# A prelude in another order: the router's columns of x in four places, a sort in smaller pieces, row moments at the end of a body

**Profile.** How to read it: one execution, slowest core, us unless ns; L and a number is a source line. 1 busy time by engine, 2 the same in 40 slices (tenths; PEclk the granted TensorE clock), 3 DMA queues, 4 the chain that set the end, 5 groups by cost and what they waited for, 6 DMA issues and landing times.

```text
span 760.7 us, 23528 instructions
## 1 busy us (share of the span) xinstructions
PE 729.6 (96%) x6923; PEld 667.0 (88%) x6923; DVE 559.6 (74%) x1312; ACT 546.8 (72%) x1639; POOL 497.0 (65%) x902
## 2 busy tenths in 40 slices
PE   5698999999999999999999999999999999999996
PEld 3477889898888999899999999899999999999985
DVE  5659898888888887875555554877777777878766
ACT  4587788888888887765666666777777777777663
POOL 1213447777777877447777775567777777776675
PEclk9899999999999999999999999999999999999999
DMA  6767436444444433332222221233333333333332
GB/s 255 247 168 189 108 88 177 127 124 123 112 111 111 116 85 86 89 92 72 72 70 70 70 73 44 71 91 96 91 96 103 101 94 99 95 96 103 83 102 66
DMA packets 105175, 81.12 MB, mean 107 GB/s; under 512 B 10024, under 2 KB 95261, under 8 KB 104611
## 3 DMA queue, kind: packets, MB, share of 16 engines
q1 hardware_dynamic: 101027, 71.97, 34.6%
q0 software_dynamic: 4096, 8.53, 4.2%
HBM read 45.67 MB, written 34.80 MB: 106 GB/s over the span
## 4 chain that ended last, share of the span: by engine, by line
PE 76%; DVE 9%; DMA 8%; ACT 3%; issue 3%; SPq 1%; DVEq 0%; ACTq 0%
PE acc L729 17%; PE arg L795 8%; PE misc L595 7%; PE misc L597 6%; PE misc L596 6%; PE arg L701 6%; PE sc L595 5%; PE sc L596 4%; PE sc L597 4%; PE acc L811 4%; PE misc L811 4%; DMA values_by_level<-p 4%; DMA val<-gates_by_part 4%; ACT expo L956 2%; DVE att L1192 2%
## 5 line engine op out<-in xcount | busy, mean ns | idle before, releaser
L956 ACT ACTIVATE expo<-arg,negG 128x128 f32<-128x128 f32 x768 | 209.0, 385 | 51.0 <-PE arg L701 48.1
L729 PE MATMUL acc<-u,att 128*128 128x128 f32 x1536 | 190.4, 277 | 0.1
L729 PEld LDWEIGHTS acc<-u,att 128*128 128x128 f32 x1536 | 180.2, 192 | 0.6 <-ACT logit L907 0.4
L1192 DVE TENSOR_TENSOR att<-sc,expo 128x512 f32<-128x512 f32 x192 | 123.2, 683 | 13.2 <-ACT expo L956 9.3
L1028 ACT ACTIVATE att<-arg,b1t 128x128 f32<-128x128 f32 x284 | 81.1, 369 | 56.5 <-PE arg L795 56.5
L866 ACT CAST z_p<-misc 128x512 fp32r<-128x512 f32 x128 | 75.2, 587 | 52.1 <-PE misc L597 44.8
L1145 DVE TENSOR_TENSOR z_p<-misc,z_p 128x512 fp32r<-128x512 f32 x128 | 85.2, 684 | 19.1 <-ACT z_p L866 18.7
L1473 POOL TENSOR_TENSOR idle<-idle 1x1 f32<-1x1 f32 x192 | 38.0, 198 | 86.6 <-ACT rstd L874 42.1
L595 PE MATMUL sc<-z_p,xT_p 128*128 128x512 f32 x192 | 81.2, 423 | 0.1
L701 PEld LDWEIGHTS arg<-val,level 117*128 117x128 f16 x2144 | 65.8, 96 | 14.4 <-issue 12.7
L595 PE MATMUL misc<-xT_p,m_p 128*128 128x256 f32 x256 | 77.3, 302 | 0.7 <-DVE z_p L1145 0.6
(11 more groups left out here) (170 smaller groups left out, 1659.9 us busy)
## 6 DMA issues: line engine op xcount, KB each, us to landing
values_by_level<-p SPq DMA_DIRECT2D x64, 217.7 KB
val<-values_by_level SPq DMA_DIRECT2D x64, 217.7 KB
rows_by_slot<-rowst SPq DMA_DIRECT2D x4, 1188.0 KB, 7.2
xs<-rows_by_slot SPq DMA_DIRECT2D x71, 66.0 KB, 1.9
y_by_slot<-got SPq DMA_DIRECT2D x71, 64.0 KB, 1.5
out<-base SPq DMA_DIRECT2D x32, 128.0 KB, 1.9
w<-in_xT SPq DMA_DIRECT2D x2, 1024.0 KB, 8.3
wstage<-in_w SPq DMA_DIRECT2D x1, 2048.0 KB, 9.6
```

The source lines that it names most:

```text
L729: mm = nc.tensor.matmul(acc[:, qt, :], att[:, n, h, :], u[:, ks, h * D:(h + 1) * D], start=(h == 0 and n < 2), stop=(h == H - 1 and n != 1))
L956: ins = nc.scalar.activation(expo[:, m, h, :].rearrange("p (a c) -> p a c", a=2), arg[:, :, h, :], ACT.Exp, bias=negG[:, k, ks, h:h + 1])
L1192: nc.vector.tensor_tensor(att[:, n, 4 * half:4 * half + 4, :], sc[:, half], expo[:, m, 4 * half:4 * half + 4, :], ALU.mult).then_inc(mult_ ...
```

**Old kernel.**

| | us |
|---|---|
| median of 3 runs (lowest to highest) | 759.71 (758.67 to 760.94) |
| the profiled execution | 762.86 |
| its span in the trace | 760.7 |
| PE busy, share of the span | 729.6, 96% |
| DVE busy | 559.6, 74% |
| ACT busy | 546.8, 72% |
| POOL busy | 497.0, 65% |

**Computes.**

```python
xn = layernorm(x)                               # 32 x 256 x 128
# attention, per batch and head (8 heads of 128)
q, k, v = xn @ Wq.T, xn @ Wk.T, xn @ Wv.T
G = cumsum(-softplus(xn @ Wg.T + bg))           # over the 256 rows
lam = softplus(xn @ Wdl.T + Lparam)             # 12 levels
A = (q @ k.T) / sqrt(128) * exp(G[t] - G[s]) * lam[t, level(t - s)]    # s <= t
att = layernorm((A @ v) @ Wo.T + xn) * ln_g + ln_b
# experts
rn = xn * rsqrt(mean(xn * xn) + 1e-6) * rms_w
logits = rn @ gate_w.T                          # 8 experts
e = argmax(logits); s = max(softmax(logits))
ffn = (silu(rn @ W1[e] + b1[e]) @ W2[e] + b2[e]) * s
out = x + att + ffn
```

**Modification.**

- The four router quarters of x's columns: quarter 0 now late in the prelude, 1 in the first body, 2 and 3 in bodies 1 and 2; the loads of the columns are moved accordingly, and the attention weights are loaded in two halves.
- The gate's mean is subtracted after the moments of x's first rows. GpSimd clears p2 and makes the first gate parts, which VectorE did; ScalarE issues three small loads.
- The first body has functions of its own on PE, ACT and DVE; batch 1's logarithms and first u copies are made ahead of it.
- The sort starts later and in smaller pieces (bodies 2 to 6). The rows are sent from body 7 on, eight a body, straight from where they stand, with no copy.
- The moments of x's rows are made one body earlier; from body 2 on they stand at the body's end on DVE.
- More bodies are written out rather than looped.

```diff
+FIRST_BESIDE = ["U0", "U1", "GT", "U2", "U3", "Z0", "Z1", "T", "Z2", "Z3", "DL"]
...
-SENDS, SENT0 = 6, 4
+SENDS, SENT0, ZEROS = 8, 7, 4
+TURNED = 4
 SEND_END = SENT0 - (-NT // SENDS)
-X_TILES = ((0, EARLY), (EARLY, FIRST), (FIRST, 28), (28, NT))
+X_TILES = ((0, EARLY), (EARLY, READY), (READY, 20), (20, 32), (32, 48), (48, NT))
+X_PART = {first: c for c, (first, _) in enumerate(X_TILES)}
...
+            for k in range(2):
+                sp.dma_start(wstage[:, 2 * k:2 * k + 2], a["w4"][2 * k:2 * k + 2].rearrange("k p d -> p k d")).then_inc(wstage_in[k], 16)
             columns(0)
-            sp.dma_start(wstage[:], a["w4"].rearrange("k p d -> p k d")).then_inc(wstage_in, 16)
-            columns(1)
...
-            sp.wait_ge(mn_full, 4)
             tiles(1)
-            columns(2)
-            columns(3)
+            columns(1)
             tiles(2)
-            for dst, name in ((kP, "c_kP"), (tileid, "c_tile"), (lng, "lng"), (lnb, "lnb")):
-                sp.dma_start(flat(dst), a[name]).then_inc(w_in, 16)
-            for dst, name in ((before, "c_before"), (allones, "c_all"), (eid, "c_eid")):
-                sp.dma_start(flat(dst), a[name].bitcast(BF16)).then_inc(w_in, 16)
+            for dst, name in ((lng, "lng"), (lnb, "lnb")):
+                sp.dma_start(flat(dst), a[name]).then_inc(lng_in, 16)
...
             value_rows(1)
+            sp.wait_ge(mn_full, 4)
+            columns(2)
+            columns(3)
             tiles(3)
+            for dst, name in ((kP, "c_kP"), (tileid, "c_tile")):
+                sp.dma_start(flat(dst), a[name]).then_inc(w_in, 16)
+            for dst, name in ((before, "c_before"), (allones, "c_all"), (eid, "c_eid")):
+                sp.dma_start(flat(dst), a[name].bitcast(BF16)).then_inc(w_in, 16)
             sp.wait_ge(zero_set, 1)
             zero_rows(0)
             body(1, 0, 1, False, False)
             body(2, 1, 0, False, False)
+            tiles(4)
             body(3, 1, 1, False, False)
+            tiles(5)
...
-                    if n == 0 and first:
-                        pe.wait_ge(logit_out, 4)
+                    if n == 0 and isinstance(b, int) and b < 3:
+                        pe.wait_ge(logit_out, b + 2)
...
+            def first_body():
+
+                scores(0, 0, 0, True, (0,))
+                r_u(0, 0, (0,))
+                scores(0, 0, 0, True, (1,))
+                r_u(0, 0, (1,))
+                pe.wait_ge(level_in, 32)
+                arguments(0, 0, 0, True)
+                r_gt(0, 1)
+                r_u(0, 0, (2, 3))
+                arguments(0, 0, 1, True)
+                scores(0, 0, 1, True)
+                router(1)
+                arguments(0, 0, 2, True)
+                turn_logits(1)
+                weigh(0, 0, True, range(H // 2))
+                scores(0, 0, 2, True)
+                r_z(0, 1, (0, 1))
+                r_turn(0, "T", 2)
+                weigh(0, 0, True, range(H // 2, H))
+                r_z(0, 1, (2, 3))
+                r_logits(0, "DL", 0, "T")
+                weigh(0, 1, True)
...
+                if quarter:
+                    pe.wait_ge(ln_step, 4 * b - 3)
+                    router(b + 1)
...
+                if quarter:
+                    turn_logits(b + 1)
...
             gate_mean()
-            router(0)
             r_turn(None, "T0", 0)
             r_logits(None, "DL0", 0, "T0")
-            turn_logits(0)
-            mn_products()
-            router(1)
+            mn_products(0)
+            mn_products(1)
+            mn_products(2)
             pe.wait_ge(mn_used, 1)
             r_z(None, 0, (0, 1))
+            mn_products(3)
+            pe.wait_ge(gate_ready, 1)
             r_turn(None, "T1", 1)
+            router(0)
             pe.wait_ge(mn_used, 2)
             r_z(None, 0, (2, 3))
             r_gt(None, 0)
-            turn_logits(1)
             r_logits(None, "DL1", 1, "T1")
-            pe.wait_ge(level_in, 32)
+            turn_logits(0)
             pe.wait_ge(mn_used, 4)
-            body(0, 0, first=True)
-            for b in range(1, 4):
+            first_body()
+            for b in range(1, TURNED + 2):
...
+            for dst, name in ((gate[:, 0:E], "gate"), (rmsw[:], "rmsw")):
+                act.dma_start(dst, a[name]).then_inc(gate_in, 16)
+            act.dma_start(zbias[:], a["zbias"]).then_inc(wlog_in, 16)
...
+            def first_body():
+                exps(0, 0, 0, True)
+                value_high(1)
+                u_out(0, 3)
+                exps(0, 0, 1, True)
+                logitsT_out(1)
+                deviations(1, EARLY, READY - EARLY)
+                logits_out(1)
+                exps(0, 0, 2, True)
+                act.wait_ge(rstd_done, 2)
+                act.wait_ge(shift_step, 4)
+                normal_rows(EARLY, READY - EARLY)
+                z_out(0, (0, 1))
+                turn(0, "T", 0)
+                z_out(0, (2, 3))
+                logits(0, "DL")
+                deviations(2, READY, FIRST - READY)
+                rms(0, 0, EARLY)
+                rms(1, EARLY, READY - EARLY)
+                rms(2, READY, FIRST - READY)
+                rows(0)
...
+                if quarter:
+                    logitsT_out(b + 1)
+                exps(b, k, 1, False)
+                if quarter:
+                    logits_out(b + 1)
...
             softlog(None, "DL0", 0)
+            weights_high(0)
             loglam(0)
             value_high(0)
+            weights_high(1)
+            weights_high(2)
+            z_out(None, (0, 1))
+            weights_high(3)
+            turn(None, "T1", 1)
+            logitsT_out(0)
+            z_out(None, (2, 3))
+            logits(None, "DL1")
             logits_out(0)
-            weights_high()
-            z_out(None, (0, 1))
-            logitsT_out(1)
-            turn(None, "T1", 1)
-            z_out(None, (2, 3))
-            logits_out(1)
-            logits(None, "DL1")
-            body(0, 0, first=True, early=True)
-            body(1, 1, early=True)
-            with act.Fori(1, STATS // 2) as i:
+            softlog(None, "DL1", 1)
+            u_out(0, 1)
+            loglam(1)
+            first_body()
...
+            def first_body():
+                softplus_scan(1)
+                gates_out(0, 1)
+                u_out(0, 2)
+                products(0, 0, 0, True)
+                parts(1)
+                dve.wait_ge(x_in[1], 16)
+                row_stats(1, EARLY, READY - EARLY)
+                products(0, 0, 1, True)
+                dve.wait_ge(x_in[2], 16)
+                row_stats(2, READY, FIRST - READY)
+                z_out(0, (0, 1))
+                products(0, 0, 2, True)
+                turn(0, "T", 0)
+                z_out(0, (2, 3))
+                minus_abs(2)
+                row_stats(3, FIRST, STEP)
+
+            def moments_of_rows(b):
+                part = X_PART.get(FIRST + STEP * b) if isinstance(b, int) else None
+                if part is not None:
+                    dve.wait_ge(x_in[part], 16)
+                row_stats(b + 3, FIRST + STEP * b, STEP)
...
-                if stats and not first:
-                    if isinstance(b, int) and b == 3:
-                        dve.wait_ge(x_in[3], 16)
-                    row_stats(b + 2, FIRST + STEP * b, STEP)
+                if stats and not late:
+                    moments_of_rows(b)
...
+                if stats and late:
+                    moments_of_rows(b)
                 next(sorting, None)
...
-                yield
-                yield
+                for _ in range(4):
+                    yield
                 dve.wait_ge(w_in, W_IN)
                 dve.wait_ge(logit_out, 4)
                 then(nc.vector.tensor_reduce(top, te(logit[:]), AX_X, ALU.max))
+                yield
...
-            centre_gate()
             dve.wait_ge(x_in[0], 16)
             row_stats(0, 0, EARLY)
             split_weights()
+            centre_gate()
             turn(None, "T0", 0)
             minus_abs(0)
             softplus_scan(0)
-            first_gate_parts()
+            weights_low(0)
             parts(0, True)
-            weights_low()
+            weights_low(1)
+            weights_low(2)
             z_out(None, (0, 1))
+            weights_low(3)
             turn(None, "T1", 1)
             z_out(None, (2, 3))
             gates_out(None, 0)
             minus_abs(1)
+            u_out(0, 0)
             sorting, scoring = sort(), scores_of_experts()
-            body(0, 0, first=True, stats=True, sorting=sorting)
-            body(1, 1, stats=True, sorting=sorting)
-            body(2, 0, stats=True, sorting=sorting)
-            body(3, 1, stats=True, sorting=sorting)
-            with dve.Fori(2, STATS // 2) as i:
+            first_body()
+            for b in range(1, 8):
+                body(b, b % 2, stats=True, sorting=sorting if b < SENT0 else iter(()))
+            dve.wait_ge(x_in[X_PART[48]], 16)
```

(206 more changed lines are left out.)

64 lines of the change are left out of this document (24 added, 40 removed).

**Predicted.** Steady bodies were taken as bound by TensorE, so gains lie only where it waits, in the prelude and first batches. Sum: 2 + 4 + 1.5 + 2 - 2 = 7.5 us, giving 752 us, range 747 to 757.5 us.

**Outcome.** Slower: a run takes 0.62% more time than it did.

The kernel became slower: 764.42 us (median of 9 runs, 762.59 to 765.36) against 759.71 us, a ratio of 1.0062 with the 95% interval 1.0047 to 1.0076, or about 4.7 us: a small loss, but the interval is clear of 1. The profiled execution after took 765.27 us, with a span of 763.4 us. That of before, 762.86 us, lay 3.15 us above its median, so that a difference of one stretch between the two traces can be off by some microseconds; the ratios decide the totals.

A forecast was written before the change was run, and what follows sets the result against it.

The forecast's parts named there:

- The start comes 2 us earlier: Prelude: GpSimd clears p2 and the gate is centred after the moments, so first rows, turn and logits come 2 us earlier.
- TensorE's stand of 4.0 us ahead of a router product goes: First body: with one router quarter there and one in each of the next two, TensorE's wait for x's columns goes, 4 us.
- 1.5 us of low clock: Window after the first body's hole: without the granted clock of 0.71 and 0.72, its work shrinks, counted as 1.5 us.
- two router quarters in later bodies cost 2 us: Bodies that TensorE nearly fills: two router quarters now lie there, so 2 us is taken back from the gain.
- Moments at the body's end and a thinner sort return 2 us: First bodies with the sort, VectorE nearly full: less waiting for the low half of the turned x, 2 us gained.
- strongest case for a slower kernel: Bodies 2 to 7: sort and moments delay VectorE's products, a microsecond each; GpSimd's gates no earlier; 763 us; chance of slower 0.05.

**Why the prediction was wrong.**

The main cause: the moments of x's rows, put at the end of the body on VectorE, arrive too late for ScalarE, whose list for the next body begins with a logarithm of them and goes on to the exponentials. With the moments put back in mid body and nothing else changed, the kernel took 757.65 us instead of 764.42. Against the kernel before, run beside each, that is a ratio of 0.9991 instead of 1.0062, or 5.4 us less. Put at the end in the kernel before, with nothing else, they took that kernel from 758.76 to 768.53 us (ratio 1.0123).

The prediction went 7.5 us down to 752 us; its steps were these.

- *The start comes 2 us earlier.* The first rows' copy for the first turn began at 7.79 us instead of 9.99, 2.2 us earlier as forecast. But the first exponentials began at 26.76 us instead of 27.61: 0.85 us of it was left at the first body. TensorE took up their arguments at 25.67 us instead of 26.14, behind scores that the new first body puts ahead of them, so a part of the gain may show in body 0 instead.
- *TensorE's stand of 4.0 us ahead of a router product goes, and 1.5 us of low clock with it; two router quarters in later bodies cost 2 us.* Right in direction, too small in size: bodies 0 to 3, together with the sort that left the first two of them, took 79.06 us instead of 90.81 in the two traces, with a granted clock of 1.00 in the stretches that had 0.71 and 0.72. Body 0 alone fell by 7.4 us. Body 1, with a router quarter and no sort, took 18.02 us, hardly above the 17.94 of later bodies, so the 2 us taken back were too much.
- *Moments at the body's end and a thinner sort return 2 us.* This step failed. What it forecast for the turned x did come: from 40 to 330 us TensorE's waits for it fell from 3.9 to 0.7 us (the 4.9 us that the prediction read held the prelude's as well). But it put the price of the late moments at nothing: it asked only what stands behind them on VectorE (the turn of x) and not who reads them. ScalarE reads them at the head of the next body, in both kernels, as the moments are in fact not made a body earlier and only their counters moved; so the end of the body left no slack. From 120 to 280 us its logarithm waited 14.8 us in 8 bodies for the moments, and TensorE 7.4 us in 7 for the exponentials behind it; before, neither wait is in that stretch. Bodies 4 to 11 took 159.33 us instead of 144.95. The Trainium skill, "PSUM — Partial Sum Buffer", section "Engine vs sequencer instructions", says that ScalarE's queue is a strict FIFO; the trace agrees, with the exponentials at 226.24 us standing behind a logarithm that began at 223.38.
- The sort's part is not shown to have returned anything. The sort was spread, not made cheaper: its pieces took VectorE 12.2 us in bodies 0 to 3 before and 11.8 us in bodies 2 to 6 after. With the moments back in mid body and x loaded earlier, TensorE waited 5.0 us from 40 to 330 us for the turned x, which stands behind a sort's piece and the moments on VectorE, and bodies 2 to 6 ran 8.0 us over the later pace, the router quarter in body 2 included. How much of this the sort alone costs was not tried.
- *Not in the sum: the loads of x.* The last megabyte of x and half a megabyte of the experts' biases were issued just ahead of batch 5's values. Their write then took 6.66 us to land, TensorE stood 3.3 us, and the granted clock was 0.72 over the 6 us behind. With the last two parts of x loaded one body earlier the kernel took 760.98 us (ratio 1.0029, 2.5 us less); with the moments back as well, 757.23 us (0.9976), so the two share part of their time. The Trainium skill, "DMA: Bandwidth & Descriptors", section "Issuing engines are not separate DMA queues", says that all transfers end up interleaved on the same 16 engines; that agrees with the values' late landing.
- *Not in the sum: where buffers lie.* The rows' staging buffer shrank from six rows to one, and everything behind it moved. With the old sizes the bodies of the second half took 17.86 us instead of 17.94, and the stretch from body 16 on 286.69 us instead of 287.84.

Between the 752 us forecast and the 764.42 measured lie 12.4 us. The moments and the loads put right together return 6.5 of them, the buffers' old places about 1.2 in the trace; the rest was not isolated, and the fastest kernel that was run took 757.23 us.

The prediction's own strongest case for a slower kernel named 763 us, by a microsecond lost on VectorE's products in each body with sort and moments, and by gates that come no earlier. That its total was near is luck: the first rows did come earlier, and the time went through ScalarE's exponentials.

Open: whether the moments at the end also delay VectorE's own next body. With ScalarE's exponentials taken ahead of its rows the wait for them vanished, but the copy of u behind the rows came late, bodies 6 to 11 took 20.1 to 21.7 us each and the kernel 778.4 us, so that the time decides nothing there. By the code neither the exponentials nor the rows of that body need the logarithm that waits; a kernel with the logarithm alone moved behind them was not run, nor one with all three repairs, moments, loads and buffer sizes.

**What to carry to other kernels.**

Before work is moved to the end of a body because its own engine has room there, look for its readers in the other engines' lists: a reader at the head of the next body turns the engine's slack into a wait, and all that stands behind that reader in its list waits too, whether or not it needs the result. A load that is not urgent is better issued where no small urgent transfer follows close behind it, and when a buffer is shrunk, the bodies that do not use it should be timed as well.

**What was not expected of the hardware.**

Moving the buffers changed the pace of products that the change does not touch: 17.86 us a body with the staging buffers of six rows, in three kernels, and 17.93 to 17.94 us with one row, in five. Each of these products is made in three passes. The second and third pass of the scores, with 512 columns, took 391 to 392 ns with six rows against 393 to 394 with one; those of the products with 256 columns 279 to 280 against 281 to 282; another product with 512 columns, of n_p and xT_p, took 393 to 396 ns either way. Which of the moved buffers sets it was not tried.
